# Layer norm of batches 2 and 3 placed earlier, and GpSimd's weight scaling in two instructions

## The chip, the cores and the metric

One Trainium2 chip, one core of it. The metric is the device time of one execution in microseconds (us), as the median of the runs. Engines in the rows: PE (TensorE matmul), PEld (TensorE weight load), DVE (VectorE), ACT (ScalarE), POOL (GpSimd), SP (SyncE, which issues most of the DMAs; SPq is its queue).

## The reference

```
x: (4, 512, 256) f32                    # B, T, D
xn = (x - mean(x)) / sqrt(var(x) + 1e-5)
q, k, v = xn @ Wq.T, xn @ Wk.T, xn @ Wv.T       # 16 heads of 16
w = softmax(q k^T / 4 + causal mask)
s = (w v) @ Wo.T
gate = silu(xn @ Wg.T); up = xn @ Wu.T          # Wg, Wu: 704 x 256, (wq - 128) * scale
g = silu((gate * up) @ Wd.T)                    # Wd: 256 x 704, (wq - 128) * scale
out = x + s * g
```

## The kernel before

The four batches of x run through one pipeline. All products that need fp32's precision are made of three passes of rounded halves (`split3`: high x high, high x low, low x high), so nearly every operand exists as a high part (rounded by ACT) and a low part (the rest, subtracted by DVE or POOL).

The order of work on each engine is written out by hand in five tables, TENSOR, SCALAR, VECTOR, GPSIMD and SYNC. An entry such as `max0.5` is the sixth unit of kind `max` in batch 0. Each engine works its table off in order; semaphores hold an instruction until its inputs are there. So an entry that waits holds everything behind it on its engine. The entries that matter here:

- Layer norm of batch b: `lxb.0` (SP, L345) loads 512 KB of x into `xin`, of which there is one; it waits until the batch before is normalised. `bnb.0` to `bnb.3` (DVE, L1033) take statistics, `momb.0` (DVE, L1066) means and variances, `rootb.0` to `rootb.3` (POOL, L1006 to L1015, 16 tiny instructions, each waiting for the one before) the inverse root, `xnb.0` to `xnb.3` (ACT, L758) write `xn`, of which there is one too; `t` (PE, L487) transposes it, `xhi` and `xlo` split it. Batch 0 has a road of its own, on DVE alone.
- Attention: `qk` (PE) projects, `qhi` and `qlo` split, `st` (SP, L374 and L380) stores the parts in a scratch in DRAM, `ld` (SP, L392 and L394) loads them back in another packing into `qp` and `kp`. `m` (PE, L581) makes scores for the row maxima, `max` (DVE, L1119) takes them, `shift` (DVE, L1133 and L1135) splits a group's maxima into a rounded part and a rest in `cn`, `c` (PE, L588) transposes `cn`, `ccp` (ACT, L821) copies it out of PSUM, `crow` (SP, L407) writes it into rows of `qp`. Then `s` (PE, L604) makes the scores less the maximum, `exp` (ACT, L870), `mask` (POOL, L988), `pv` (PE, L620).
- Feed-forward: `gu` (PE, L426 to L428 with `guh`), `tanh` and `up` (ACT), `gate` (DVE, L1093), `hid` (POOL, L959), `hhi` (ACT, L801), `hlo` (POOL, L966), `dn` (PE). Their weights for `dn` are loaded by `lwd`, made ready by `wds` (L946) and `wdc` (L952) on POOL, and split by `wdh` (ACT, L896) and `wdl` (DVE, L1243 and L1245).
- `lr` (SP, L366) loads x again for the residual, 512 KB into `xr`.

A PSUM bank is named behind the @ in TENSOR, and a unit of PE waits until the last user of its bank is through (`take`).

Of the kernel before, what the change touches and what calls it, by code (L numbers as in the profile page):

```python
# [70 lines left out]
up1.5 hhi1.4 zcp0.3 exp1.0 vcp1.0 hhi1.5 vcp1.1 zhi0.1 ccp1.1 xhi2.0 exp1.1 exp1.2 exp1.3 xhi2.1 fth1.0 exp1.4
qhi2.0 exp1.5 zcp1.0 exp1.6 exp1.7 qhi2.1 ccp1.2 exp1.8 exp1.9 qhi2.2 exp1.10 zcp1.1 exp1.11 exp1.12 qhi2.3
exp1.13 exp1.14 fth1.1 ccp1.3 zhi1.0 tanh2.0 up2.0 hhi2.0 tanh2.1 up2.1 tanh2.2 up2.2 hhi2.1 hhi2.2 exp1.15
tanh2.3 zcp1.2 exp1.16 exp1.17 exp1.18 up2.3 exp1.19 xn3.0 xn3.1 xn3.2 xn3.3 ccp2.0 hhi2.3 tanh2.4 up2.4 tanh2.5
up2.5 exp2.0 hhi2.4 zcp1.3 vcp2.0 ccp2.1 hhi2.5 vcp2.1 zhi1.1 xhi3.0 xhi3.1 qhi3.0 exp2.1 exp2.2 exp2.3 fth2.0
exp2.4 exp2.5 qhi3.1 qhi3.2 zcp2.0 exp2.6 exp2.7 fth2.1 ccp2.2 qhi3.3 tanh3.0 up3.0 exp2.8 exp2.9 hhi3.0 ccp2.3
exp2.10 tanh3.1 zcp2.1 exp2.11 exp2.12 up3.1 exp2.13 exp2.14 hhi3.1 exp2.15 tanh3.2 up3.2 zcp2.2 exp2.16 exp2.17
exp2.18 exp2.19 tanh3.3 up3.3 hhi3.2 ccp3.0 hhi3.3 zhi2.0 zcp2.3 exp3.0 vcp3.0 vcp3.1 exp3.1 ccp3.1 zhi2.1
exp3.2 tanh3.4 exp3.3 exp3.4 up3.4 exp3.5 ccp3.2 hhi3.4 tanh3.5 up3.5 zcp3.0 exp3.6 exp3.7 hhi3.5 exp3.8 exp3.9
exp3.10 ccp3.3 zcp3.1 exp3.11 exp3.12 exp3.13 fth3.0 exp3.14 zhi3.0 exp3.15 zcp3.2 exp3.16 exp3.17 exp3.18  # L80
# [8 lines left out]
max1.4 max1.5 shift1.0 gate1.4 max1.6 max1.7 gate1.5 max1.8 max1.9 norm0.3 shift1.1 hst1.0 zlo0.1 xlo2.0 max1.10
max1.11 xlo2.1 max1.12 u1.0 qlo2.0 max1.13 max1.14 shift1.2 norm1.0 qlo2.1 max1.15 qlo2.2 fin0.0 max1.16 max1.17  # L90
max1.18 norm1.1 qlo2.3 bn3.0 bn3.1 bn3.2 bn3.3 max1.19 mom3.0 shift1.3 u1.1 fin0.1 zlo1.0 gate2.0 max2.0 max2.1
max2.2 gate2.1 gate2.2 max2.3 max2.4 max2.5 gate2.3 shift2.0 norm1.2 max2.6 max2.7 gate2.4 max2.8 max2.9 gate2.5
shift2.1 norm1.3 hst2.0 zlo1.1 xlo3.0 xlo3.1 qlo3.0 u2.0 max2.10 qlo3.1 max2.11 qlo3.2 max2.12 max2.13 max2.14
# [1198 lines left out]
```

## Time and profile before

| | |
|---|---|
| median of 3 runs | 296.73 us (294.91 to 300.1) |
| the profiled execution | 300.1 us, its span 298.3 us |
| PE busy | 280.6 us, 94% of the span |
| DVE, ACT, POOL busy | 208.7, 176.7 and 136.5 us |
| mean granted clock of TensorE | 0.975 |

The span runs from the first to the last instruction; the time has 1.8 us more around it. The profiled execution is the longest of the three.

### The profile page before, as it was taken

How to read it: one execution, taken by the hardware profiler on the slowest of the kernel's cores; microseconds unless marked ns; L12 is line 12 of the kernel's file. 1: busy time of each engine (PE TensorE's matmuls, PEld its weight loads, DVE VectorE, ACT ScalarE, POOL GpSimd, SP SyncE). 2: the span in 40 equal slices, each digit the busy share in tenths (PEclk: the TensorE clock that was granted, in tenths of full speed). 3: DMA queues.
4: the chain of work that ended last, by engine and by line, in shares of the span. 5: the costliest groups of instructions: out<-in, count | busy, mean ns of one | idle time of the engine just before them, and what ended most of it. 6: DMA issues, size and time to landing. Idle time of an engine off the chain costs nothing.

```text
span 298.3 us, 5990 instructions
## 1 busy us (share of the span) xinstructions
PE 280.6 (94%) x2102; PEld 208.4 (70%) x2102; DVE 208.7 (70%) x722; ACT 176.7 (59%) x260; POOL 136.5 (46%) x244
## 2 busy tenths in 40 slices
...
PEclk9999999795799999999999999999999999999999
...
GB/s 266 184 3 39 167 164 136 178 211 141 191 108 189 28 0 2 7 2 79 188 199 241 190 28 2 4 70 164 193 166 156 2 3 40 74 24 121 2 0 73
DMA packets 20529, 30.09 MB, mean 101 GB/s; under 512 B 2308, under 2 KB 10116, under 8 KB 20500
## 3 DMA queue, kind: packets, MB, share of 16 engines
...
q10 hardware_dynamic: 452, 0.67, 0.6%
q8 instruction: 17, 0.28, 0.4%
q14 instruction: 12, 0.10, 0.1%
...
## 4 chain that ended last, share of the span: by engine, by line
PE 58%; DVE 24%; DMA 7%; ACT 5%; issue 3%; SPq 1%; POOL 1%; ACTq 0%; DVEq 0%
PE ps L426 12%; DVE ps L1119 12%; PE ps L427 10%; PE ps L428 10%; PE ps L620 7%; PE ps L604 6%; PE ps L581 6%; DMA kp<-qk_scratch 4%; ACT pt L870 3%; DVE mx L1119 2%; DMA qk_scratch<-hid 2%; PE ps L670 2%; DVE cn L1135 1%; DMA xin<-in_x 1%; DVE gul L1230 1%
## 5 line engine op out<-in xcount | busy, mean ns | idle before, releaser
L1119 DVE CUSTOM_DVE_ANT_0 ps<-ps,later 128x512 f32<-128x512 f32 (+3 forms) x256 | 117.1, 525 | 24.3 <-PE ps L581 24.0
L870 ACT ACTIVATE pt<-ps 128x1024 f32<-128x1024 f32 x80 | 78.9, 1030 | 9.5 <-PE ps L604 9.0
L988 POOL TENSOR_SCALAR_AFFINE_SELECT pt<-pt 128x256 f32<-128x256 f32 (+1 forms) x112 | 47.2, 438 | 77.5 <-ACT pt L870 76.8
L959 POOL TENSOR_TENSOR hid<-hid 128x512 f32<-128x512 f32 (+1 forms) x24 | 30.8, 1286 | 33.7 <-DVE hid L1093 20.5
L426 PE MATMUL ps<-xh,guh 128*128 128x512 f32 x88 | 38.0, 432 | 1.3 <-ACT ctr L821 1.1
L1119 DVE DVE_READ_ACCUMULATOR2_ANT mx<- 128x1 f32 x256 | 36.1, 141 | 0.0
L427 PE MATMUL ps<-xl,guh 128*128 128x512 f32 x88 | 35.3, 402 | 0.0
L620 PE MATMUL ps<-pt,vt 128*17 128x512 f32 (+3 forms) x480 | 35.2, 434 | 0.1
L428 PE MATMUL ps<-xh,gul 128*128 128x512 f32 x88 | 35.2, 400 | 0.0
L604 PE MATMUL ps<-qp,kp 50*128 50x512 f32 (+3 forms) x256 | 33.1, 351 | 2.1 <-ACT pt L870 1.8
L581 PE MATMUL ps<-kp,qp 48*128 48x512 f32 (+3 forms) x256 | 31.4, 343 | 1.2 <-DMA kp<-qk_scratch 0.9
L604 PEld LDWEIGHTS ps<-qp,kp 50*128 50x128 f32 x256 | 20.1, 185 | 14.3 <-issue 7.3
L966 POOL TENSOR_TENSOR hl<-hid,hh 128x512 fp32r<-128x512 f32 x20 | 25.7, 1289 | 7.9 <-ACT hh L801 7.7
L581 PEld LDWEIGHTS ps<-kp,qp 48*128 48x128 f32 x256 | 21.2, 190 | 10.3 <-issue 7.6
L620 PEld LDWEIGHTS ps<-pt,vt 128*17 128x17 f32 x480 | 12.6, 97 | 21.0 <-issue 16.1
L426 PE MATMUL ps<-wdh,hh 128*128 128x256 f32 x80 | 24.0, 300 | 0.0
L837 ACT COPY zbuf<-ps 128x512 f32<-128x512 f32 x15 | 8.8, 587 | 25.1 <-PE ps L620 22.7
L428 PE MATMUL ps<-wdh,hl 128*128 128x256 f32 x80 | 22.6, 282 | 0.0
L427 PE MATMUL ps<-wdl,hh 128*128 128x256 f32 x80 | 22.6, 282 | 0.0
L782 ACT ACTIVATE hid<-ps,hsg 128x512 f32<-128x512 f32 (+1 forms) x24 | 16.4, 684 | 10.4 <-PE ps L428 5.1
L426 PEld LDWEIGHTS ps<-xh,guh 128*128 128x128 f32 x88 | 17.1, 195 | 7.6 <-ACT ctr L821 1.5
L1093 DVE SCALAR_TENSOR_TENSOR hid<-hid,ps 128x512 f32<-128x512 f32 (+1 forms) x24 | 16.3, 682 | 7.3 <-ACT hid L782 7.3
...
## 6 DMA issues: line engine op xcount, KB each, us to landing
...
```

The costliest lines, as they stand in the source:

```text
L426: nc.tensor.matmul(dst, lh, rh, start=start, stop=False)
L427: nc.tensor.matmul(dst, lh, rl, start=False, stop=False)
L428: return nc.tensor.matmul(dst, ll, rh, start=False, stop=stop)
L581: mm = nc.tensor.matmul(ps[:, base + e, c:c + w], qp[part, place(b, half), col, i * P:(i + 1) * P], kp[part, place(b, half), col, 0:w], st ...
L604: mm = nc.tensor.matmul(ps[:, base + e, c:c + T - j * P], kp[part, place(b, half), col, j * P:(j + 1) * P], qp[part, place(b, half), col, ...
L620: mm = nc.tensor.matmul(ps[32 * a:32 * a + HD + 1, bank, j * P:], vt[:, j, GH * g + a, :], pt[:, pair_slot(n + kk) + e, c:c + T - j * P], ...
L782: nc.scalar.activation(hid[part, m % 2, 0, :], ps[part, BANK["gu", b, 2 * m], :], ACT.Tanh, scale=hsg[part, m:m + 1]).then_inc(tanh_done, 1)
L870: nc.scalar.activation(pt[:, at:at + 2, :], ps[:, base:base + 2, :], ACT.Exp, scale=SCALE).then_inc(exp_done, 1)
L959: nc.gpsimd.tensor_tensor(a, a, hid[part, m % 2, 1, :], ALU.mult).then_inc(h_done, 1)
L966: nc.gpsimd.tensor_tensor(hl[:, m, :], hid[:, m % 2, 0, :], hh[:, m, :].bitcast(F32), ALU.subtract).then_inc(hlo_done, 1)
L988: mm = nc.gpsimd.affine_select(out=diag, in_=diag, compare_op=ALU.is_ge, fill=0.0, base=0, pattern=[[0, diag.shape[1]], [1, P]], channel_m ...
L1119: mm = nc.vector.tensor_tensor_reduce(part, part, later[:, T - w:], -1.0, HUGE, ALU.add, ALU.min, mx[:, n % 2, to:to + 1])
```

## The change

Four edits:

1. In the tables, the layer norm of batch 2 (`lx2`, `bn2`, `mom2`, `root2`, `xn2`) moves from batch 1's attention into batch 0's, and that of batch 3 from the end of batch 1 to where batch 2's was or ahead of it. On SP `lr0.0` moves too, from behind `crow0.3` to behind `st0.3`. PE's table stays as it is.
2. `wds` and `wdc`, six instructions each of 128x256, become one each of 128x1536; `wdh`'s wait is for 1 in place of 6.
3. `shift`'s first instruction is a `tensor_copy` in place of an add of zeros.
4. `qk0.1` doesn't wait for `xlo_done` any more (`qd0.0`, ahead of it on PE, waits for the same value).

```diff
@@ SCALAR, two of the lines
-vcp0.0 hhi0.4 tanh0.5 up0.5 vcp0.1 xhi1.0 xhi1.1 exp0.0 ccp0.1 exp0.1 hhi0.5 exp0.2 qhi1.0 qhi1.1 exp0.3 exp0.4
+vcp0.0 hhi0.4 tanh0.5 up0.5 vcp0.1 xhi1.0 xhi1.1 xn2.0 exp0.0 ccp0.1 exp0.1 hhi0.5 exp0.2 qhi1.0 qhi1.1 exp0.3
+exp0.4 xn2.1 xn2.2 exp0.5 xn2.3 woh0.0 exp0.6 exp0.7 exp0.8 exp0.9 qhi1.2 ccp0.2 qhi1.3 wdh0.0 zcp0.0 ccp0.3
+tanh1.5 up1.5 hhi1.4 zcp0.3 exp1.0 vcp1.0 hhi1.5 vcp1.1 zhi0.1 ccp1.1 xhi2.0 exp1.1 exp1.2 exp1.3 xhi2.1 xn3.0
+xn3.1 xn3.2 xn3.3 fth1.0 exp1.4 qhi2.0 exp1.5 zcp1.0 exp1.6 exp1.7 qhi2.1 ccp1.2 exp1.8 exp1.9 qhi2.2 exp1.10
@@ VECTOR, one of the lines
-qlo0.2 max0.0 gate0.0 max0.1 max0.2 gate0.1 qlo0.3 gate0.2 max0.3 max0.4 gate0.3 shift0.0 gate0.4 max0.5 max0.6
+qlo0.2 max0.0 gate0.0 max0.1 max0.2 gate0.1 qlo0.3 gate0.2 bn2.0 bn2.1 bn2.2 bn2.3 mom2.0 max0.3 max0.4 gate0.3
@@ GPSIMD, the first line
-root1.0 root1.1 root1.2 root1.3 hid0.0 hlo0.0 hid0.1 hlo0.1 hid0.2 hlo0.2 hid0.3 hid0.4 hlo0.3 hlo0.4 hid0.5
+root1.0 root1.1 root1.2 root1.3 hid0.0 hlo0.0 hid0.1 hlo0.1 hid0.2 root2.0 root2.1 hlo0.2 hid0.3 root2.2 hid0.4
@@ SYNC
-lx1.0 st0.1 st0.2 ld0.0 ld0.1 ld0.2 st0.3 crow0.0 ld0.3 crow0.1 lwo0.0 lwd0.0 st1.0 st1.1 lx2.0 ld1.0 crow0.2
-st1.2 ld1.1 st1.3 crow0.3 lr0.0 ld1.2 ld1.3 crow1.0 crow1.1 st2.0 crow1.2 st2.1 lx3.0 ld2.0 st2.2 so0.0 ld2.1
+lx1.0 st0.1 st0.2 lx2.0 ld0.0 ld0.1 ld0.2 st0.3 lr0.0 crow0.0 ld0.3 crow0.1 lwo0.0 lwd0.0 st1.0 st1.1 lx3.0
+ld1.0 crow0.2 st1.2 ld1.1 st1.3 crow0.3 ld1.2 ld1.3 crow1.0 crow1.1 st2.0 crow1.2 st2.1 ld2.0 st2.2 so0.0 ld2.1
@@ project_qk
-                if c == (0 if b else 1):
+                if b and c == 0:
                     pe.wait_ge(xlo_done, KD * (b + 1))
@@ round_d
-                act_e.wait_ge(wd_scaled, HT)
+                act_e.wait_ge(wd_scaled, 1)
@@ shift_d, scale_d
-                for m in range(HT):
-                    part = raw_d[:, m * D:(m + 1) * D]
-                    nc.gpsimd.tensor_scalar(part, part.bitcast(I32), -ZERO_POINT, None, ALU.add).then_inc(wd_shifted, 1)
+                nc.gpsimd.tensor_scalar(raw_d, raw_d.bitcast(I32), -ZERO_POINT, None, ALU.add).then_inc(wd_shifted, 1)
-                for m in range(HT):
-                    part = raw_d[:, m * D:(m + 1) * D]
-                    pool.wait_ge(wd_shifted, m + 1)
-                    nc.gpsimd.tensor_tensor(part, part, sdb[:], ALU.mult).then_inc(wd_scaled, 1)
+                pool.wait_ge(wd_shifted, 1)
+                raw_d3 = raw_d.rearrange("p (m n) -> p m n", m=HT)
+                nc.gpsimd.tensor_tensor(raw_d3, raw_d3, sdb[:].rearrange("p (o n) -> p o n", o=1).to_broadcast([P, HT, D]),
+                                        ALU.mult).then_inc(wd_scaled, 1)
@@ shift
-                zeros = cn[:, 32:48].rearrange("p (r a) -> p r a", r=2)
-                nc.vector.tensor_tensor(parts[:, :, 0, :].bitcast(F32R), mg, zeros, ALU.add).then_inc(cn_done, 1)
+                nc.vector.tensor_copy(parts[:, :, 0, :].bitcast(F32R), mg).then_inc(cn_done, 1)
```

What stands in a row on SP in batch 0, before and then now. The stores are `st0.1` (L374) and `st0.2` (L380), the packed loads `ld0.0` (into `qp`) and the first of `ld0.1` (into `kp`), and L345 is a load of x:

```order
L374 DMA qk_scratch<-xr 4x16x512 x4
L380 DMA qk_scratch<-u 8x16x512 x2
L392 DMA qp<-qk_scratch 32x2x512
L394 DMA qp<-qk_scratch 16x2x512
L392 DMA qp<-qk_scratch 32x2x512
L394 DMA qp<-qk_scratch 16x2x512
L392 DMA kp<-qk_scratch 32x2x512
```

```order
L374 DMA qk_scratch<-xr 4x16x512 x4
L380 DMA qk_scratch<-u 8x16x512 x2
L345 DMA xin<-in_x 128x4x256
L392 DMA qp<-qk_scratch 32x2x512
L394 DMA qp<-qk_scratch 16x2x512
L392 DMA qp<-qk_scratch 32x2x512
L394 DMA qp<-qk_scratch 16x2x512
L392 DMA kp<-qk_scratch 32x2x512
```

The load of batch 2's x moved between the stores and the packed loads of batch 0. On DVE a little later, before and now: `gate0.1` (L1093), `qlo0.3` (L1080), `gate0.2`, then the maxima `max0.3` (L1119). Lines behind L949 stand two or three lower in the changed kernel, so L1033 is L1031 there:

```order
L1093 SCALAR_TENSOR_TENSOR hid<-hid,ps 128x512
L1080 TENSOR_TENSOR hh<-ps,pt 128x512
L1093 SCALAR_TENSOR_TENSOR hid<-hid,ps 128x512
L1119 ISA ps,mx<-ps,later 128x384
L1119 ISA mx 128x1
```

```order
L1091 SCALAR_TENSOR_TENSOR hid<-hid,ps 128x512
L1078 TENSOR_TENSOR hh<-ps,pt 128x512
L1091 SCALAR_TENSOR_TENSOR hid<-hid,ps 128x512
L1031 BN_STATS stats<-xin 128x6 x4
L1064 BN_AGGR mv<-stats 128x2 x4
L1117 ISA ps,mx<-ps,later 128x384
L1117 ISA mx 128x1
```

The statistics of batch 2 now stand between `gate0.2` and `max0.3`. On ACT late in batch 1, before and now: `exp1.19` (L870), the normalising of batch 3 (L758), `ccp2.0` (L821), `hhi2.3` (L801) and `tanh2.4` (L782):

```order
L870 ACTIVATE pt<-ps 128x1024
L758 ACTIVATE xn<-xin,shf,nw 128x256 x4
L821 CAST ctr<-ps 32x128
L801 CAST hh<-hid 128x512
L782 ACTIVATE hid<-ps,hsg 128x512
```

```order
L870 ACTIVATE pt<-ps 128x1024
L821 CAST ctr<-ps 32x128
L801 CAST hh<-hid 128x512
L782 ACTIVATE hid<-ps,hsg 128x512
```

The normalising of batch 3 is gone from there; it stands behind `xhi2.1` now.

## Rows read from the trace of the kernel before

**Rows 1.** The page: the span, busy time, granted clock in 40 slices, chain by engine

```profile
span 298.3 us, 5990 instructions
...
PE 280.6 (94%) x2102; PEld 208.4 (70%) x2102; DVE 208.7 (70%) x722; ACT 176.7 (59%) x260; POOL 136.5 (46%) x244
...
PEclk9999999795799999999999999999999999999999
...
PE 58%; DVE 24%; DMA 7%; ACT 5%; issue 3%; SPq 1%; POOL 1%; ACTq 0%; DVEq 0%
```

**Rows 2.** PE, timeline: start us, us, engine, line, operation, operands, count, [idle before <-releaser]

```profile
42.24 0.30 PE L588 MATMUL ps<-ident,cn 128*128 128x128 f32 x1 [0.67 <-DVE cn L1135]
...
42.47 0.73 PE L581 MATMUL ps<-kp,qp 48*128 48x512 f32 x4
...
52.86 0.33 PE L588 MATMUL ps<-ident,cn 128*128 128x128 f32 x1 [1.47 <-DVE xl L1074]
...
65.95 0.92 PE L604 MATMUL ps<-qp,kp 50*128 50x384 f32 x6 [1.12 <-ACT pt L870]
...
69.40 0.47 PE L588 MATMUL ps<-ident,cn 128*128 128x128 f32 x1
...
153.92 0.30 PE L588 MATMUL ps<-ident,cn 128*128 128x128 f32 x1 [0.71 <-DVE cn L1135]
...
161.13 0.96 PE L581 MATMUL ps<-kp,qp 48*128 48x512 f32 x8 [0.92 <-DMA kp<-qk_scratch]
...
178.62 0.51 PE L426 MATMUL ps<-xh,guh 128*128 128x512 f32 x1 [1.06 <-ACT ctr L821]
```

**Rows 3.** Windows: length, busy PE, PEld, DVE, ACT, POOL; granted clock, DMA share, GB/s

```profile
25.00:33.00 8.00, 7.75 (x39) 6.01 (x38) 6.53 (x20) 5.55 (x10) 2.58 (x2) 1.00 0.32 66
37.00:43.00 6.00, 5.33 (x27) 3.77 (x25) 5.66 (x20) 3.34 (x6) 3.69 (x4) 1.00 0.97 178
58.00:60.00 2.00, 2.00 (x15) 1.57 (x15) 1.27 (x4) 1.89 (x3) 0.31 (x1) 0.98 1.07 356
68.50:78.70 10.20, 10.08 (x29) 7.24 (x30) 8.74 (x32) 3.64 (x5) 8.93 (x15) 0.51 0.75 162
142.00:152.00 10.00, 10.00 (x98) 7.42 (x97) 7.99 (x31) 5.89 (x7) 4.22 (x8) 1.00 0.97 196
```

**Rows 4.** DVE, timeline, columns as in rows 2

```profile
36.99 0.57 DVE L1119 CUSTOM_DVE_ANT_0 ps<-ps,later 128x384 f32<-128x384 f32 x1 [1.75 <-PE ps L581]
...
40.82 1.27 DVE L1135 TENSOR_TENSOR cn<-mx,cn 128x16 f32<-128x16 f32 x1
...
68.14 0.28 DVE L1135 TENSOR_TENSOR cn<-mx,cn 128x16 f32<-128x16 f32 x1
...
150.33 1.41 DVE L1033 BATCH_NORM_STATS2 stats<-xin 128x6 f32<-128x256 f32 x4 [0.99 <-DMA xin<-in_x]
```

**Rows 5.** POOL and ACT, timeline

```profile
40.78 1.28 POOL L959 TENSOR_TENSOR hid<-hid 128x512 f32<-128x512 f32 x1 [0.88 <-DVE hid L1093]
...
176.36 2.10 ACT L758 ACTIVATE xn<-xin,shf,nw 128x256 f32<-128x256 f32 x4
```

**Rows 6.** SP's queue, timeline: stores of batch 0, the first packed load

```profile
27.16 2.38 SPq L380 DMA_DIRECT2D qk_scratch<-u  x2
...
30.37 2.82 SPq L392 DMA_DIRECT2D qp<-qk_scratch  x1
```

**Rows 7.** Time to landing: the three x loads of L345

```profile
DMA to landing us min/median/max: 5.9/9.1/9.4
```

**Rows 8.** Time to landing: L394 as issued at 36.52, last of the packed loads

```profile
DMA to landing us min/median/max: 5.7/5.7/5.7
```

**Rows 9.** Groups by form: count | busy us, mean ns | idle before

```profile
L1066 DVE BATCH_NORM_AGGREGATE mv<-stats 128x2 f32<-128x6 f32 x12 | 1.1, 156 | 0.0
...
L946 POOL TENSOR_SCALAR zbuf<-zbuf 128x256 f32<-128x256 int32 x6 | 4.9, 852 | 0.0
L952 POOL TENSOR_TENSOR zbuf<-zbuf,sdb 128x256 f32<-128x256 f32 x6 | 4.2, 729 | 0.0
```

More of the change, by code:

```diff
@@ L71 @@
[L71 to L80, printed above, removed]
@@ new lines @@
+xn3.1 xn3.2 xn3.3 fth1.0 exp1.4 qhi2.0 exp1.5 zcp1.0 exp1.6 exp1.7 qhi2.1 ccp1.2 exp1.8 exp1.9 qhi2.2 exp1.10
+zcp1.1 exp1.11 exp1.12 qhi2.3 exp1.13 exp1.14 fth1.1 ccp1.3 zhi1.0 tanh2.0 up2.0 hhi2.0 tanh2.1 up2.1 tanh2.2
+up2.2 hhi2.1 hhi2.2 exp1.15 tanh2.3 zcp1.2 exp1.16 exp1.17 exp1.18 up2.3 exp1.19 ccp2.0 hhi2.3 tanh2.4 up2.4
+tanh2.5 up2.5 exp2.0 hhi2.4 zcp1.3 vcp2.0 ccp2.1 hhi2.5 vcp2.1 zhi1.1 xhi3.0 xhi3.1 qhi3.0 exp2.1 exp2.2 exp2.3
+fth2.0 exp2.4 exp2.5 qhi3.1 qhi3.2 zcp2.0 exp2.6 exp2.7 fth2.1 ccp2.2 qhi3.3 tanh3.0 up3.0 exp2.8 exp2.9 hhi3.0
@@ L82 @@
+ccp2.3 exp2.10 tanh3.1 zcp2.1 exp2.11 exp2.12 up3.1 exp2.13 exp2.14 hhi3.1 exp2.15 tanh3.2 up3.2 zcp2.2 exp2.16
+exp2.17 exp2.18 exp2.19 tanh3.3 up3.3 hhi3.2 ccp3.0 hhi3.3 zhi2.0 zcp2.3 exp3.0 vcp3.0 vcp3.1 exp3.1 ccp3.1
+zhi2.1 exp3.2 tanh3.4 exp3.3 exp3.4 up3.4 exp3.5 ccp3.2 hhi3.4 tanh3.5 up3.5 zcp3.0 exp3.6 exp3.7 hhi3.5 exp3.8
+exp3.9 exp3.10 ccp3.3 zcp3.1 exp3.11 exp3.12 exp3.13 fth3.0 exp3.14 zhi3.0 exp3.15 zcp3.2 exp3.16 exp3.17
+exp3.18 fth3.1 exp3.19 zca3.3 zcb3.3 zha3.1 zhb3.1
 """
@@ L89 @@
[L89 to L93, printed above, removed]
@@ new lines @@
+shift0.0 gate0.4 max0.5 max0.6 max0.7 max0.8 max0.9 gate0.5 shift0.1 xlo1.0 xlo1.1 hst0.0 qlo1.0 qlo1.1 max0.10
+max0.11 max0.12 wol0.0 max0.13 max0.14 shift0.2 max0.15 max0.16 qlo1.2 max0.17 max0.18 qlo1.3 bn3.0 bn3.1 bn3.2
+bn3.3 wdl0.0 max0.19 mom3.0 shift0.3 norm0.0 gate1.0 norm0.1 u0.0 zlo0.0 gate1.1 max1.0 u0.1 gate1.2 max1.1
+max1.2 gate1.3 max1.3 norm0.2 max1.4 max1.5 shift1.0 gate1.4 max1.6 max1.7 gate1.5 max1.8 max1.9 norm0.3
+shift1.1 hst1.0 zlo0.1 xlo2.0 max1.10 max1.11 xlo2.1 max1.12 u1.0 qlo2.0 max1.13 max1.14 shift1.2 norm1.0 qlo2.1
@@ new lines @@
+max1.15 qlo2.2 fin0.0 max1.16 max1.17 max1.18 norm1.1 qlo2.3 max1.19 shift1.3 u1.1 fin0.1 zlo1.0 gate2.0 max2.0
+max2.1 max2.2 gate2.1 gate2.2 max2.3 max2.4 max2.5 gate2.3 shift2.0 norm1.2 max2.6 max2.7 gate2.4 max2.8 max2.9
+gate2.5 shift2.1 norm1.3 hst2.0 zlo1.1 xlo3.0 xlo3.1 qlo3.0 u2.0 max2.10 qlo3.1 max2.11 qlo3.2 max2.12 max2.13
+max2.14 norm2.0 shift2.2 max2.15 max2.16 max2.17 u2.1 qlo3.3 max2.18 gate3.0 max2.19 shift2.3 fin1.0 max3.0
+max3.1 gate3.1 max3.2 norm2.1 max3.3 max3.4 max3.5 max3.6 max3.7 gate3.2 shift3.0 max3.8 gate3.3 max3.9 max3.10
```

27 lines of the change are left out of this document (10 added, 17 removed).

## The prediction, made before the changed kernel ran

> **What bounds the kernel now.** I read the page first. TensorE (PE) is busy for 280.6 of 298.3 us, DVE for 208.7, and the chain of work that ended last gives PE 58%, DVE 24% and DMA 7% [rows 1]. So an edit can only buy time by removing idle time of PE, 17.7 us in all, over half of it at the two ends of the span, which the change doesn't touch. Then I read the timeline of PE for the idle time ahead of an instruction. Ahead of the places near the change it is 0.67, 1.47, 1.12, 0.71, 0.92 and 1.06 us [rows 2]. Three of these lie in 150 to 180 us, where layer-norm work of batch 3 stands: those are what the change can win. The others lie in 40 to 70 us, where layer-norm work of batch 2 will now stand: those are what it can make worse. Last I read the granted clock: it drops to its lower level (1.2 GHz, granted 0.5) twice, once for a part of 52 to 60 us and once from 68.5 to 78.7 us, each time within some 3 us of a wait of PE's of over 1 us [rows 1 to 3]. At half speed 10.2 us cost up to 5.1 us.
>
> The sum is made on the profiled execution, 300.1 us with a span of 298.3. It is the longest of the three runs shown (median 296.73), so I add the difference to the median.
>
> **The change, part by part.**
>
> *The tail of batch 1 loses the statistics of batch 3.* Before, DVE waits 0.99 us for `xin`, then works 1.41 us on `bn3` [rows 4] and 4 x 0.156 = 0.6 us on `mom3` (pipelined 0.4) [rows 9], all ahead of `shift1.3`, for which PE waits 0.71 us at 153.92 [rows 2]. 2.8 us leave DVE's path, so the whole 0.71 goes. Gain 0.7.
>
> *`lx3` leaves SP's queue ahead of batch 2's packed loads.* Its 0.52 MB stood in front of `ld2.0` and `ld2.1` in a stretch in which the DMA engines are busy for 0.97 of the time at 196 GB/s [rows 3]. PE waits 0.92 us at 161.13 for the last of these loads [rows 2]. PE itself arrives 0.7 earlier now, so the wait would grow to 1.6; the transfer removed is worth 0.52 MB / 196 GB/s = 2.7 us of that queue. So all 0.92 goes, and nothing replaces it. Gain 0.9.
>
> *`xn3` and `root3` leave ACT and POOL at 163 to 178 us.* `xn3` is 2.10 us on ACT [rows 5] and stands directly ahead of `ccp2.0`, for which PE waits 1.06 us at 178.62 [rows 2]. Gone. `xn3` now stands ahead of `fth1.0` and `exp1.4` at 128 us, where PE doesn't wait; I cost it at nothing, because ACT idles there, and at 0.3 us if that cover is thin. Gain 1.1, less 0 to 0.3.
>
> Together at most 2.7 us; I take 2.5 and keep 1.6 to 2.7 for the range, since a wait that was second may come to stand first.
>
> *`lx2`, `bn2`, `mom2` and `root2` enter batch 0.* This is the costly part. `lx2` (0.52 MB) now stands between `st0.2` and `ld0.0`. SP is through with `st0.2` at 27.16 + 2.38 = 29.5 us. The next issue, at 30.37, was held for 2.82 us, up to 33.2 [rows 6], while the DMA engines were busy for only 0.32 of the time [rows 3]: the queue is blocked at its head by the small stores of `st0.1`, not by bandwidth. So `lx2` is issued at 29.5, but I expect it to move only from 33 us on. When does it land? The three x loads took 5.9, 9.1 and 9.4 us [rows 7]: 35.4 at the earliest, 39.0 at the latest; with about 4.5 us from 33.2 on (the shortest, 5.9, less what it may have stood in the queue) it is 37.7, which I take, as the blocked issue is the nearest row. From there `bn2` 1.41 and `mom2` 0.4 to 0.6 give 39.6 us for the start of `max0.3`, which started at 36.99 [rows 4]: 2.6 us later (0.3 to 3.9). DVE has an idle 1.75 us ahead of it [rows 4], already in that sum. From 37 us on DVE is busy for 5.66 of 6 us [rows 3] up to `shift0.0`, on which PE waits at 42.24 already [rows 2]. So PE waits 2.6 us longer there.
>
> The other road to the same place are the packed loads. The last load of half 0 was issued at 36.52 and took 5.7 us [rows 8], so it landed at 42.2 us; `m0.5` started on PE at 42.47 [rows 2]. The loads have no slack at all. 0.52 MB ahead of them in the queue costs 0.52/356 = 1.5 us at the best rate of a stretch, which is also one of x rows (58 to 60 us), and 0.52/178 = 2.9 us at the rate of 37 to 43 us [rows 3]. So `m0.5` waits 1.3 to 2.7 us longer by this road. The two roads run side by side and the longer counts. Loss 2.5, range 1.3 to 3.9. Nothing behind it gives this back by itself: DVE is the engine that PE waits for until 52.86, where 1.47 us of idle time stay as they are.
>
> `root2` waits on POOL for `mom2`, with `hlo0.2`, `hid0.3` and through them `tanh0.4` behind it. `hlo0.2` comes 2.6 + 1.7 us late, `tanh0.4` with it, but `gate0.4` stands on DVE behind the delayed `shift0.0` and so isn't later than that. Nothing to add. `xn2.0` ahead of `exp0.0` (0.6 us on ACT) meets a stretch in which PE waits for DVE; `xn2.1` to `xn2.3` stand around `exp0.5`, whose bank PE takes 2 us later. `lx3` takes the old place of `lx2` and waits for `xn2.3`, some 2 us longer, with batch 1's packed loads behind it, which PE wants only a whole feed-forward stage later. `lr0` ahead of `ld0.3` adds a transfer in front of half 1's loads, for which PE shows no wait [rows 2]. Both cost nothing while that cover lasts, and up to 1 us otherwise.
>
> *`wds` and `wdc` as one instruction each.* POOL's six of 0.852 us (and six of 0.729) [rows 9]: a product 512 wide takes 1.28 [rows 5] and one 256 wide 0.729, so 0.55 us per 256 columns plus some 0.18 fixed: six in one take about 3.5 us for `wdc` and 4 for `wds`, 1.4 us less in all. `wdl0.0` on DVE stands behind other work of DVE. Gain nothing.
>
> *`shift` with a copy in place of the add of zeros.* Sixteen instructions of about 0.17 us, now about 0.17 us. Nothing. *The wait removed from `project_qk`* was met long before. Nothing.
>
> **A lock between DVE and POOL.** `shift`'s second instruction, L1135, lasts 1.27 us at 40.82 and ends just with POOL's `hid` product (40.78 + 1.28) [rows 4, 5]; beside the six short ones of `wds` it lasted 0.28 us at 68.14 [rows 4]. The Trainium skill (SBUF — State Buffer, "Who interferes with whom") says that a DVE instruction with two SBUF inputs and a GpSimd instruction that reads SBUF exclude one another for a whole instruction, and that a `tensor_copy` in a 2-port mode takes the pair as well. The first row agrees with it; the second is shorter than the rule would make it. By the rule a single `wds` of about 4 us would hold `shift0.2` to its end.
>
> **The sum.** +2.5 - 2.5 + 0.2 (a small share of the lock) = +0.2 us: 296.73 + 0.2, say 297.0 us.
>
> **Rivals.**
> 1. *Slower: the new wait takes the clock with it.* PE's queue is empty from about 41.5 us. With the loss above it stands still for 3.3 us in one piece, longer than any wait here, and the waits ahead of both drops were shorter (1.47 and 1.12, each with a shorter one close by) [rows 2]. If the clock falls there for as long as in 68.5 to 78.7 us, that is up to 5.1 us, less the 2.1 us or so that PE idles around 52.86 anyway: +3.0. With `lx2` at its late end (+1.4) it is +4.6, 301.3 us; only where the later drop grows too does it pass 302.7. It decides from an idle stretch of PE above some 2 us near 42 us. Against it: PE is busy without a gap before. 299.5 to 302 us.
> 2. *Faster: `lx2` lands in time.* If twelve idle DMA engines carry it past the blocked ones, it lands at 35.4 us, `bn2` fits into DVE's idle 1.75 us, and only the packed loads' 1.3 us are lost: 296.7 + 1.3 - 2.7 = 295.3. If one of the two drops of the clock goes as well, because the work falls otherwise, up to 5 us more: 290 to 295.
> 3. *The lock holds `shift0.2` for all of `wds`.* At 68.14 with about 2.7 us left of a 4 us instruction. L1135 ended at 68.42 and PE took its result at 69.40 [rows 2, 4], so 1.0 us is free and 1.5 us reach PE: 298.5 us.
> 4. *The change does nothing where it should win:* PE's three waits at 150 to 180 us are replaced by others. Then only the loss is left: 299.2 us.
>
> **How the numbers follow.** Forecast 0.42, rival 1 0.20, rival 2 0.20 (half of it with a better clock), rival 3 0.10, rival 4 0.08. The runs of the kernel before alone spread from 294.91 to 300.1, and 2% (5.9 us) is about what a measurement here can tell from no change. 80% lie between 291.5 and 302.0. Faster by over 2% (under 290.8) needs the clock's help on top of the gain: 0.11. Slower by over 2% (above 302.7) is rival 1 at its end with something more: 0.11. Within: 0.78.
>
> **What would show it.** Right: the last x load of batch 0 lands at 36 to 39 us, PE's wait ahead of its first `L588` is about 3 us instead of 0.67, the packed loads land near 44 us, and PE shows no wait for `shift1.3`, for batch 2's packed loads and for `ccp2.0`. A DVE instruction of `shift` of over 2 us beside `wds` would be rival 3; a third low stretch of the clock at 43 to 55 us rival 1. I am wrong if the x load passes the stores, or if PE's idle time at 150 to 180 us stays at 2.7 us.

## The result, and the profile after

| | before | after |
|---|---|---|
| median of 3 runs | 296.73 us (294.91 to 300.1) | 302.75 us (302.47 to 303.03) |
| profiled execution, its span | 300.1, 298.3 us | 302.35, 300.6 us |

The medians of three runs differ by 6.0 us. The ratio after to before takes in more runs of after, up to 304.75 us: 1.0261, 95% interval 1.0205 to 1.0318, which is 7.7 us (6.1 to 9.4). After is slower either way. The forecast was 297.0 us with a range up to 302.0. The ratios are of fast runs alone, while before's profiled execution, at 300.1 us, is a slow one. So the two profiles differ by 2.3 us only; the experiments below, each timed beside before on one chip, divide the rest.

The page of after answers to [rows 1]. PE is busy for 4.2 us less and yet the span is longer, so idle time of PE has grown by 6.5 us. The mean granted clock is 0.975 in both profiles:

```profile
span 300.6 us, 5978 instructions
...
PE 276.4 (92%) x2102; PEld 206.3 (69%) x2102; DVE 211.2 (70%) x722; ACT 176.5 (59%) x260; POOL 134.8 (45%) x234
...
PEclk9999995999699999999999999999999999999998
...
PE 62%; DVE 27%; DMA 5%; issue 2%; SPq 2%; ACT 0%; ACTq 0%
```

The timeline of PE answers to [rows 2]:

```profile
48.64 0.45 PE L588 MATMUL ps<-ident,cn 128*128 128x128 f32 x1 [7.17 <-DVE cn L1132]
...
60.91 0.33 PE L588 MATMUL ps<-ident,cn 128*128 128x128 f32 x1 [1.48 <-DVE xl L1072]
...
77.48 0.45 PE L588 MATMUL ps<-ident,cn 128*128 128x128 f32 x1 [1.70 <-DVE cn L1132]
...
158.65 0.27 PE L588 MATMUL ps<-ident,cn 128*128 128x128 f32 x1
```

The first transpose of `cn` waits 7.17 us where it waited 0.67, and starts 6.4 us later. The third waits 1.70 us where it waited for nothing. The one at 158.65, which waited 0.71 us, waits for nothing now. Windows (columns of [rows 3]) show the same:

```profile
25.00:33.00 8.00, 7.74 (x39) 6.01 (x38) 6.53 (x20) 5.56 (x10) 2.59 (x2) 1.00 0.34 70
37.00:43.00 6.00, 4.47 (x22) 3.30 (x18) 1.30 (x4) 1.61 (x3) 0.77 (x1) 1.00 1.01 193
43.00:48.00 5.00, 0.00 (x0) 0.00 (x0) 4.93 (x24) 1.26 (x2) 3.27 (x8) 0.84 0.95 180
48.00:54.80 6.80, 6.16 (x29) 4.83 (x30) 4.95 (x15) 1.97 (x4) 4.25 (x8) 0.62 0.53 160
...
156.00:184.00 28.00, 28.00 (x186) 21.07 (x185) 18.64 (x66) 15.59 (x26) 15.50 (x18) 1.00 0.54 140
```

In 37 to 43 us DVE is busy for 1.30 us (before 5.66), in 43 to 48 us PE for nothing, and from there to 54.8 us PE is granted 0.62 of its clock. From 156 to 184 us PE has no gap: none of the three late waits is there. (Not all of that is the change's doing, as copy_only shows below.)

What DVE waited for (its timeline, answering to [rows 4]), with the lock further down:

```profile
41.70 1.40 DVE L1031 BATCH_NORM_STATS2 stats<-xin 128x6 f32<-128x256 f32 x4 [6.55 <-DMA xin<-in_x]
...
43.44 0.54 DVE L1117 CUSTOM_DVE_ANT_0 ps<-ps,later 128x384 f32<-128x384 f32 x1
...
74.42 2.55 DVE L1130 CAST cn<-mx 128x16 fp32r<-128x16 f32 x1
77.00 0.33 DVE L1132 TENSOR_TENSOR cn<-mx,cn 128x16 f32<-128x16 f32 x1
```

POOL's two large instructions stand in the place of the twelve of [rows 9]:

```profile
72.84 4.11 POOL L944 TENSOR_SCALAR zbuf<-zbuf 128x1536 f32<-128x1536 int32 x1
...
77.63 3.48 POOL L949 TENSOR_TENSOR zbuf<-zbuf,sdb 128x1536 f32<-128x1536 f32 x1
```

SP's queue, answering to [rows 6]: the load of x takes the held place.

```profile
27.08 2.52 SPq L380 DMA_DIRECT2D qk_scratch<-u  x2
29.64 3.03 SPq L345 DMA_DIRECT2D xin<-in_x  x1
```

Its time to landing (answering to [rows 7], and this one alone), and below it that of the last packed load of half 0, issued at 37.22 (answering to [rows 8]):

```profile
DMA to landing us min/median/max: 12.0/12.0/12.0
```

```profile
DMA to landing us min/median/max: 8.6/8.6/8.6
```

So x lands at 41.7 us (29.64 + 12.0; the landing row is rounded), and the packed loads at 37.22 + 8.6 = 45.8 us against 42.2. PE, which started `m0.5` at 49.02, did not wait for these: DVE's lateness covers them.

### The profile page after: what moved, and what is told of

The parts are those of the page before. It is cut to its first block, busy times and chain, and to the rows that moved or that the text cites. A ratio compares the mean times of both kernels' runs of the same rounds, so it can differ in the third digit from the quotient of the medians.

```text
span 300.6 us, 5978 instructions
## 1 busy us (share of the span) xinstructions
PE 276.4 (92%) x2102; PEld 206.3 (69%) x2102; DVE 211.2 (70%) x722; ACT 176.5 (59%) x260; POOL 134.8 (45%) x234
## 4 chain that ended last, share of the span: by engine, by line
PE 62%; DVE 27%; DMA 5%; issue 2%; SPq 2%; ACT 0%; ACTq 0%
PE ps L426 13%; DVE ps L1117 13%; PE ps L428 11%; PE ps L427 11%; PE ps L604 8%; PE ps L620 7%; PE ps L581 6%; DMA xin<-in_x 5%; DVE mx L1117 2%; PE ps L670 2%; DVE cn L1132 1%; DVE stats L1031 1%; PE ps L677 1%; DVE cn L1130 1%; DVE gul L1227 1%
## 5 line engine op out<-in xcount | busy, mean ns | idle before, releaser
L870 ACT ACTIVATE pt<-ps 128x1024 f32<-128x1024 f32 x80 | 78.9, 1030 | 8.3 <-PE ps L604 8.0
L426 PE MATMUL ps<-xh,guh 128*128 128x512 f32 x88 | 36.9, 419 | 0.3 <-DVE u L1078 0.3
L620 PE MATMUL ps<-pt,vt 128*17 128x512 f32 (+3 forms) x480 | 35.2, 434 | 0.1
L428 PE MATMUL ps<-xh,gul 128*128 128x512 f32 x88 | 34.5, 392 | 0.0
L427 PE MATMUL ps<-xl,guh 128*128 128x512 f32 x88 | 34.4, 390 | 0.0
L782 ACT ACTIVATE hid<-ps,hsg 128x512 f32<-128x512 f32 (+1 forms) x24 | 16.4, 685 | 16.3 <-POOL hl L964 9.4
## 6 DMA issues: line engine op xcount, KB each, us to landing
xin<-in_x SPq DMA_DIRECT2D x3, 512.0 KB, 10.2
```

The costliest lines, as they stand in the source:

```text
L426: nc.tensor.matmul(dst, lh, rh, start=start, stop=False)
L427: nc.tensor.matmul(dst, lh, rl, start=False, stop=False)
L428: return nc.tensor.matmul(dst, ll, rh, start=False, stop=stop)
L620: mm = nc.tensor.matmul(ps[32 * a:32 * a + HD + 1, bank, j * P:], vt[:, j, GH * g + a, :], pt[:, pair_slot(n + kk) + e, c:c + T - j * P], ...
L782: nc.scalar.activation(hid[part, m % 2, 0, :], ps[part, BANK["gu", b, 2 * m], :], ACT.Tanh, scale=hsg[part, m:m + 1]).then_inc(tanh_done, 1)
L870: nc.scalar.activation(pt[:, at:at + 2, :], ps[:, base:base + 2, :], ACT.Exp, scale=SCALE).then_inc(exp_done, 1)
```

## The experiments

Fifteen kernels ran, in five groups; those of a group share one chip with runs of the kernel before, whose medians were 296.72, 296.75, 296.91, 297.05 and 297.62 us. Each ratio and difference to before below is to the runs of its own group.

**Which of the edits loses?** Three kernels take the change apart.

```diff
 order_only: after's five tables and its edit 4, the rest as before
 fuse_only:  before, with wds and wdc as one instruction each
 copy_only:  before, with
-                nc.vector.tensor_tensor(parts[:, :, 0, :].bitcast(F32R), mg, zeros, ALU.add)
+                nc.vector.tensor_copy(parts[:, :, 0, :].bitcast(F32R), mg)
```

> The tables of the change alone, with the six-part weight scaling and the add of zeros as before. My theory: two mechanisms cost the time, the late x load of batch 2 (DVE held 6.6 us ahead of the statistics, PE idle 7.2 us at its first L588) and the lock (a copy of 2.55 us beside the one long shift of the weights, PE idle 1.7 us at 77 us). This kernel keeps the first and not the second: PE idle near 7 us at the first L588, L1133 and L1135 near 68 to 76 us at 0.2 to 0.8 us each, 301.0 to 302.0 us. Rival, the order costs all of it: 302.7. Rival, the two long instructions cost most: 298.

> The kernel before with the weight scaling in one instruction each, nothing else. If the lock holds any DVE instruction of shift with two SBUF inputs, L1133 or L1135 near 68 us lasts 2 to 3 us, DVE is that much late and PE about 1 to 1.5 us: 297.5 to 298.5 us. If only the copy is held (it takes a port that the add doesn't), both stay under 0.4 us and the time stays at 296 to 297.

> The kernel before with the copy in place of the add of zeros in shift, nothing else. Theory: sixteen instructions of the same 0.17 us; beside the six short weight instructions the copy can be held for what is left of one, up to 0.85 us, which the free 1.0 us behind it covers: 296 to 297 us. Rival: it is held in more places, each time a mask runs on GpSimd, and costs 1 us or more.

order_only: 302.81 us (301.14 to 303.32), ratio 1.0192 [1.0131, 1.0253]. fuse_only: 297.54, ratio 1.0049 [1.0008, 1.0089]. copy_only: 297.69, ratio 1.0046 [1.0009, 1.0082]. The tables are the loss: order_only came out at its first rival's 302.7. The other two expectations give 297.5 to 298.5, which fuse_only met, and 296 to 297, which copy_only passed by 0.7 us. PE's timeline of order_only has the wait, and the second transpose behind it:

```profile
48.74 0.44 PE L588 MATMUL ps<-ident,cn 128*128 128x128 f32 x1 [6.99 <-DVE cn L1135]
...
60.93 0.33 PE L588 MATMUL ps<-ident,cn 128*128 128x128 f32 x1 [1.48 <-DVE xl L1074]
```

fuse_only shows that the add of zeros is held too, beside POOL's 4.11 us instruction, so its second theory, that only the copy is held, is wrong (timelines of POOL, DVE and PE):

```profile
66.82 4.11 POOL L944 TENSOR_SCALAR zbuf<-zbuf 128x1536 f32<-128x1536 int32 x1
...
68.41 1.66 DVE L1131 TENSOR_TENSOR cn<-mx,cn 128x16 fp32r<-128x16 f32 x1
...
70.42 0.44 PE L588 MATMUL ps<-ident,cn 128*128 128x128 f32 x1 [0.66 <-DVE cn L1133]
```

In copy_only, beside six short instructions, the copy is not held:

```profile
68.22 0.17 DVE L1132 CAST cn<-mx 128x16 fp32r<-128x16 f32 x1
68.43 0.28 DVE L1134 TENSOR_TENSOR cn<-mx,cn 128x16 f32<-128x16 f32 x1
```

So the 1.0 us that copy_only's median lies above before has no hold there to show for it, and stays open; the interval of its ratio begins at 1.0009.

**Is it SP's queue that makes x late?** x2_act_queue issues the load on ACT's queue; x2_first leaves it on SP's, ahead of the stores.

```diff
 x2_act_queue: SYNC without lx2.0; SCALAR: ... xn1.3 lxa2.0 tanh0.0 ...
 x2_first:
-lx1.0 st0.1 st0.2 lx2.0 ld0.0
+lx1.0 lx2.0 st0.1 st0.2 ld0.0
```

> The changed kernel with one edit: the x load of batch 2 is issued on ScalarE's DMA queue, right behind the normalising of batch 1 (about 27 us), and not on SP's behind the stores. If the head of SP's queue (the small stores) makes it late, it lands within 4 to 6 us, by 33 us, statistics fit into DVE's idle time, PE's wait at the first L588 falls to 0.7 to 2 us, and the time to 295 to 298 us. If the DMA engines themselves are the limit, it lands no earlier than 38 us and the time stays above 300.

> Edit: after, with lx2.0 ahead of st0.1 and st0.2 on SP's queue, right behind lx1.0.
> Theory, the landing of x at 41.7 us is set by the stores st0.1 and st0.2 that are issued ahead of it (they load a few of the DMA engines, and x is spread over all of them): x then lands 8 to 9.5 us after its issue as the other loads of x did (9.1, 9.4), at 35 to 37 us, VectorE's wait falls from 6.55 to under 2 us, and the time is 297 to 299.5 us; the stores are late instead by about 2 us.
> Rival, x is slow at this place whatever goes ahead of it (the loads of weights and the packed tiles share the engines): it lands after 39 us, and the time stays above 300 us.

x2_act_queue: 300.29 us, ratio 1.0115 [1.0055, 1.0175]. Issued at 26.70 us, x still lands 11.3 us later:

```profile
38.07 1.41 DVE L1035 BATCH_NORM_STATS2 stats<-xin 128x6 f32<-128x256 f32 x4 [3.05 <-DMA xin<-in_x]
```

The second case of the expectation came about: a landing no earlier than 38 us and a time above 300. SP's queue is not the cause, or not alone. But the DMA engines were not all at their limit either: of the 16 increments of x's semaphore, twelve had come by 30.2 us and the last four at 35.7 to 38.0. So four of sixteen shares were behind.

x2_first: 301.68 us, ratio 1.0158 [1.0102, 1.0214]. SP's queue, and the landing of the load at its head:

```profile
26.86 0.38 SPq L345 DMA_DIRECT2D xin<-in_x  x1
27.29 3.55 SPq L374 DMA_DIRECT2D qk_scratch<-xr  x4
```

```profile
DMA to landing us min/median/max: 3.6/3.6/3.6
```

Ahead of the stores x takes 3.6 us, less than I expected; behind them 12.0. Yet the time hardly falls. PE's wait has moved to the packed loads, which neither theory for this kernel foresaw:

```profile
42.29 0.30 PE L588 MATMUL ps<-ident,cn 128*128 128x128 f32 x1 [0.81 <-DVE cn L1132]
...
46.08 1.22 PE L581 MATMUL ps<-kp,qp 48*128 48x512 f32 x4 [3.49 <-DMA kp<-qk_scratch]
```

**Is DVE's wait the loss, or the place of the load?** bn_late moves the users of x back and leaves the load; load_only does to before nothing but the move of the load.

```diff
 bn_late, against after:
   VECTOR  bn2.* mom2.0 from behind gate0.2 to behind hst0.0
   GPSIMD  root2.* to behind mask0.3;  SCALAR  xn2.* to behind woh0.0
 load_only, against before:
-st0.2 ld0.0 ... st1.1 lx2.0 ld1.0
+st0.2 lx2.0 ld0.0 ... st1.1 ld1.0
```

> Edit: after, with only the consumers of x of batch 2 moved back: bn2 and mom2 behind hst0.0 on VectorE, root2 behind mask0.3 on GpSimd, xn2 behind woh0.0 on ScalarE. The load lx2.0 stays where the change put it, ahead of the packed loads on SP's queue, and these still land late (45.9 us in after, 42.2 before).
> Theory, VectorE's wait of 6.55 us for x is the loss of batch 0: the first transpose of the sums then no longer waits 7.17 us, at most the lateness of the packed loads (3.7 us) shows in part; the time is 295.5 to 298.5 us, what is left being the held copy and the gains of the late waits.
> Rival, the packed loads that were moved behind the load of x cost as much: scores of the second group start 3.7 us late or more, and the time stays at 300 us or above.

> Edit: the kernel before, with lx2.0 alone moved on SP's queue behind st0.2 (ahead of the packed loads), and all that uses x of batch 2, and all of batch 3, left in its old place.
> Theory, the load of x costs by itself where it goes ahead of the packed loads, as x2_first (PE waited 3.49 us for them) and bn_late (2.83 us) showed: the packed loads of the first half land 3 to 4 us late (45 to 46 us), PE waits 2.5 to 3.5 us for them before the scores at 43 us, and the time is 299 to 301 us, though no engine waits for x itself.
> Rival, the packed loads wait for VectorE's or GpSimd's part of the change and not for the load: PE's wait there stays under 1 us and the time is within 1 us of before.

bn_late: 307.86 us, ratio 1.0359 [1.0308, 1.041], far above the theory; its rival said 300 or above. Its timeline shows two losses, one of them of my making: `root2`, now behind `mask0.3`, found its input ready, but its 16 tiny instructions, each waiting for the one before, took POOL from 65.03 to 69.5 us, and the mask that PE needed next stood behind them.

```profile
45.73 1.22 PE L580 MATMUL ps<-kp,qp 48*128 48x512 f32 x4 [2.83 <-DMA kp<-qk_scratch]
...
70.22 4.47 PE L619 MATMUL ps<-pt,vt 128*17 128x512 f32 x32 [3.34 <-POOL pt L985]
```

It cannot price DVE's wait. load_only prices the place of the load: 302.36 us (302.15 to 302.78), ratio 1.0184 [1.0142, 1.0226], 5.45 us over before, though no engine waits for x at that place. PE's timeline, then a window of the profile with the clock:

```profile
42.19 0.30 PE L588 MATMUL ps<-ident,cn 128*128 128x128 f32 x1 [0.67 <-DVE cn L1135]
46.35 1.22 PE L581 MATMUL ps<-kp,qp 48*128 48x512 f32 x4 [3.87 <-DMA kp<-qk_scratch]
58.38 0.33 PE L588 MATMUL ps<-ident,cn 128*128 128x128 f32 x1 [1.47 <-DVE xl L1074]
```

```profile
44.00:51.00 7.00, 4.64 (x22) 3.80 (x24) 2.70 (x8) 1.15 (x3) 1.26 (x1) 0.51 0.49 134
42.20:58.40 16.20, 10.86 (x64) 8.34 (x64) 10.38 (x38) 5.77 (x11) 5.45 (x5) 0.79 0.58 126
```

The same 64 matmuls in the kernel before:

```profile
42.20:52.90 10.70, 9.16 (x64) 6.89 (x64) 10.35 (x38) 5.73 (x11) 5.45 (x5) 1.00 0.60 146
```

From the first transpose to the second it takes 16.19 us instead of 10.62: 3.87 us of wait and 10.86 - 9.16 = 1.70 us because PE was granted 0.51, its lower level of 1.2 GHz, behind the wait. 5.57 us in all, and 5.45 in the medians.

**Would a later load do?** mended puts it behind `st0.3`, with six parts and the add of zeros; mended_both has the large instructions and the copy.

```diff
 mended, against bn_late
-lx1.0 st0.1 st0.2 lx2.0 ld0.0 ld0.1 ld0.2 st0.3 lr0.0 crow0.0
+lx1.0 st0.1 st0.2 ld0.0 ld0.1 ld0.2 st0.3 lx2.0 crow0.0       (lr0.0 behind crow0.3)
```

> Edit: the tables of bn_late, with lx2.0 on SP's queue behind st0.3 (so behind the first three packed loads and the store of the second group) and lr0.0 back behind crow0.3; the shift and scale in six parts and the add of zeros as before. So batch 2's x is early by half a batch only where nothing waits for it, and batch 3's is early as in after.
> Theory, the three late waits that the change removed (0.71, 0.92 and 1.06 us before 153.92, 161.13 and 178.62 us) are its whole gain and do not need the loss at batch 0: 294.2 us (293 to 295.5).
> Rival, the gains show only as slack, since PE is granted its lower clock or waits elsewhere for what it won: 296 to 297.5 us.

> Edit: mended with the one-piece shift and scale on GpSimd and the copy in place of the add of zeros, as in after.
> Theory, the copy beside the one 4.11 us instruction is held 2.5 us and PE waits 1 to 1.7 us for it: 0.8 to 1.7 us over mended.
> Rival, VectorE has slack at the place and nothing shows: within 0.4 us of mended.

303.29 us, ratio 1.0207 [1.016, 1.0255], and 302.26 us, ratio 1.0169 [1.0109, 1.0229]: both expectations failed. The wait for packed loads is gone (`L587` starts at 42.25 as before), but the same `root2`, from 60.51 to 65.4 us on POOL, stands in front of the masks again:

```profile
66.16 4.43 PE L619 MATMUL ps<-pt,vt 128*17 128x512 f32 x32 [4.67 <-POOL pt L987]
```

With this wait in front the two kernels do not tell the lock's price: PE waits 1.70 us for the copy in mended_both, and its median is 1.0 us lower all the same.

**What are the late gains, and the lock, worth alone?**

```diff
 late_half, against before (batch 2 untouched)
   SYNC    lx3.0 behind crow1.0;   VECTOR  bn3.* mom3.0 behind shift1.2
   GPSIMD  root3.0 root3.1 behind mask1.10, root3.2 root3.3 behind mask1.14
   SCALAR  xn3.0 xn3.1 behind zhi1.0, xn3.2 xn3.3 behind hhi2.0
 late_half_both: and one-piece wds, wdc, and the copy
```

> Edit: the kernel before, with batch 3's start alone earlier and batch 2's untouched: lx3.0 behind crow1.0 on SP's queue, bn3 and mom3 behind shift1.2 on VectorE, root3 behind mask1.10 and mask1.14 on GpSimd, xn3 behind zhi1.0 and hhi2.0 on ScalarE.
> Theory, the gains of the change are at 150 to 180 us and need nothing of batch 0: the waits before 153.92, 161.13 and 178.62 us (2.69 us in all) shrink to under 1 us, and the time is 294.2 us (293 to 295.5), faster than both kernels.
> Rival, the three waits are not independent (the work moved away lets the engines meet the next operand as late): under 0.7 us is won, 296 us or above.

> Edit: late_half with the one-piece shift and scale on GpSimd and the copy in place of the add of zeros, as in after.
> Theory, the copy is held beside the one 4.11 us instruction (2.55 us in after, against 1.66 us of the add of zeros in fuse_only): PE waits 1.5 to 1.8 us for it before the transpose at 69 us, and the time is 1.2 to 2.2 us above late_half.
> Rival, VectorE has slack there and the wait is won back by the half batch that follows: within 0.6 us of late_half.

late_half: 295.17 us (293.46 to 297.76, 10 runs), ratio 0.9945 [0.9902, 0.9988]. It has the lowest median of all, under both kernels, and its interval lies just under 1: the version to keep, though a gain this far under 2% is small beside the scatter. None of the three waits is left:

```profile
138.00:174.00 36.00, 36.00 (x267) 26.78 (x267) 26.54 (x95) 22.77 (x35) 21.75 (x40) 1.00 0.65 161
```

They were 2.69 us in before's profile; the medians show 1.74, and their interval (0.4 to 2.9 us) holds both. The lower figure has a reason in the rows. copy_only leaves batch 3 where it was, and of the three waits it has one in full. These are the same three places in its PE timeline:

```profile
153.15 0.30 PE L588 MATMUL ps<-ident,cn 128*128 128x128 f32 x1 [0.21 <-DVE cn L1134]
...
159.36 0.91 PE L581 MATMUL ps<-kp,qp 48*128 48x512 f32 x6
...
176.82 0.50 PE L426 MATMUL ps<-xh,guh 128*128 128x512 f32 x1 [1.06 <-ACT ctr L821]
```

The 0.71 us is 0.21 and the 0.92 us is gone, with nothing of batch 3 moved. fuse_only, load_only and split_only (below) leave batch 3 alone too. They wait 0.40, 0.28 and 0.67 us at the first place, nothing, nothing and 0.25 at the second, and 1.06 to 1.07 at the third. So only the third wait, for `ccp2.0`, is a steady one, and in these four kernels 1.3 to 2.0 us in all was there to win.

late_half_both: 296.28 us, ratio 0.9963 [0.9934, 0.9993], 1.1 us above late_half, with ranges that overlap; the rows are plainer. In DVE's and PE's timelines:

```profile
67.89 2.55 DVE L1130 CAST cn<-mx 128x16 fp32r<-128x16 f32 x1
...
70.94 0.45 PE L588 MATMUL ps<-ident,cn 128*128 128x128 f32 x1 [1.70 <-DVE cn L1132]
```

In late_half the same matmul starts at 67.89 and waits 0.20 us.

**Is it the shape of the stores?** Each store of `st0.1` has 64 partitions, as 4 x 16 in DRAM. Split into 16 stores, once with the load of x on ACT's queue (x2_act_split), once without any other edit (split_only), once in after (after_split), and once with six parts and the add of zeros (split_six_parts).

```diff
-                            sp.dma_start(qk_dram[0, row, 0, 4:8, s], stage(b, c)[s][64 * row:64 * row + 64]
+                            for a in range(4):
+                                lo = 64 * row + 16 * a
+                                sp.dma_start(qk_dram[0, row, 0, 4 + a, s], stage(b, c)[s][lo:lo + 16]
```

> Edit: x2_act_queue, with each of the four stores of st0.1 (64 partitions, its outer dimension 4) written as four stores of 16 partitions each, 16 stores in all for the same bytes, and the waits that count them raised to match.
> In x2_act_queue x of batch 2 was issued on ScalarE's queue at 26.70 us and landed 11.3 us later at a DMA share of 0.52 to 0.60, while in x2_first, issued ahead of the stores, it took 3.6 us.
> Theory, the four stores keep a few DMA engines busy for long and x has a share on each of those: with the stores spread over all engines x lands 3.5 to 6 us after its issue, at 30 to 33 us, and VectorE's wait of 3.05 us for it goes. SP needs up to 5 us longer for the 16 issues, so the packed loads land later and TensorE waits for them in its place: the time is 300 to 304 us. An estimate after the Trainium skill (DMA: Bandwidth & Descriptors, on why a DMA increments its semaphore by 16) gives the same sign, since by it the number of engines of a DMA follows from its outer dimensions: 4 for these stores, 16 for x.
> Rival, x is held by the bytes of the stores or by the memory, however they are spread: it still lands 9 us or more after its issue.

> Edit: the kernel before, with the four stores of st0.1 written as 16 of 16 partitions each, nothing else. It tells whether x2_act_split won by the early start of batch 2 or by the spread stores alone.
> Theory, the stores hold only what is queued behind them on a few engines: the packed loads of before are issued 4 us later by SP but no longer stand behind the stores, and land within 1 us of 42.2 us, as in before: within 1 us of before.
> Rival, the spread stores are themselves the gain: 294.5 to 295.5 us, and the early start of batch 2 in x2_act_split costs what batch 3's wins.

> Edit: after, with st0.1's stores in 16 as in x2_act_split, and the load of x left on SP's queue behind st0.2.
> Theory, with the stores spread the load of x is no longer held: it is issued at about 33 us, behind 7.4 us of issues, and lands some 4 us later, at 37 us, for which VectorE waits 1 to 2 us; the packed loads are late by 1.5 to 2.5 us. TensorE's wait at batch 0 shrinks from 7.17 to 1.5 to 3 us: 297 to 300 us.
> Rival, the place on SP's queue ahead of the packed loads is what costs, whatever the stores do: 301 us or above.

> Edit: x2_act_split with GpSimd's shift and scale in six parts and the add of zeros, as in the kernel before.
> Theory, the wait of 1.71 us before the transpose at 70.22 us is the held copy and goes with it, as in late_half against late_half_both (1.1 us of median): 295.5 to 296 us, faster than the kernel before by over 1 us.
> Rival, the wait is taken by another operand: within 0.5 us of x2_act_split.

x2_act_split: 296.99 us, ratio 0.9976 [0.9942, 1.0011], 3.3 us under x2_act_queue by the medians of two chips, and below my 300 to 304. Issued at 26.79, x landed in

```profile
DMA to landing us min/median/max: 3.7/3.7/3.7
```

and PE waits little at batch 0, for `cn` and for the packed loads:

```profile
42.27 0.30 PE L590 MATMUL ps<-ident,cn 128*128 128x128 f32 x1 [0.82 <-DVE cn L1138]
43.25 0.74 PE L583 MATMUL ps<-kp,qp 48*128 48x512 f32 x4 [0.68 <-DMA kp<-qk_scratch]
```

So the four stores set x's landing in x2_act_queue: with them split x takes 3.7 instead of 11.3 us. The split changes two things at once, though: the bytes are spread over more engines, and nine of the 16 stores are issued only behind x. That the four stores sit on a part of the engines is seen from the semaphores of before and after: each has four increments that come as data lands, the last at 35.2 to 35.6 us. Each store of `st0.2` (256 KB, 8 x 16 in DRAM) has eight, the last at 38.0 to 38.4; a load of x has sixteen.

split_only: 297.74, ratio 1.0016 [0.998, 1.0053]; the split is no gain by itself. split_six_parts: 296.53, ratio 0.9995 [0.9959, 1.0031]; the wait of 1.71 us is gone, but its median is only 0.5 us under x2_act_split's, on another chip, and its ratio is not lower: the gain of over 1 us that I expected is not shown.

after_split: 304.15 us, ratio 1.0245 [1.0163, 1.0326]. Here the rival was right. SP's queue, and DVE:

```profile
32.67 0.59 SPq L345 DMA_DIRECT2D xin<-in_x  x1
33.31 1.41 SPq L394 DMA_DIRECT2D qp<-qk_scratch  x1
```

```profile
41.46 1.41 DVE L1033 BATCH_NORM_STATS2 stats<-xin 128x6 f32<-128x256 f32 x4 [6.47 <-DMA xin<-in_x]
```

The stores of `st0.1` are spread and SP isn't held, but the load is issued at 32.67 and takes 8.8 us. Two things could do that: the eight packed loads issued behind it, or the two stores of `st0.2`, which stand just ahead of it and are not split. The increments of x point at the stores: eight come at 36.3 to 36.4 us, 3.7 us after the issue, as fast as with nothing in the way, and eight at 38.7 to 41.4; the last of `st0.2`'s lands at 38.2. In after it is the same, eight at 35.5 to 35.8 us and eight at 37.7 to 41.7. And mended has the case without stores. There the load of batch 3's x is issued at 67.57 us, when all stores have landed (67.1), with four packed loads right behind it:

```profile
67.57 0.38 SPq L344 DMA_DIRECT2D xin<-in_x  x1
67.99 0.69 SPq L391 DMA_DIRECT2D qp<-qk_scratch  x1
```

```profile
DMA to landing us min/median/max: 4.1/4.1/4.1
```

So each of the two groups of stores is enough by itself to make x late: `st0.1` in x2_act_queue, `st0.2` in after_split. Packed loads behind x cost it little where there are four; what eight of them add is not shown, since no run splits `st0.2` too.

## Why the prediction was wrong

**What bounds the kernel** was read rightly. **Where the gains lie** was right for one wait of three. In after all three are absent. But the wait for the packed loads, 0.92 us in before's profile, is 0 to 0.25 in the four kernels that leave batch 3 alone, and the one for `shift1.3` is 0.21 to 0.67. The prediction took both from one execution. The gain is 1.7 us by late_half's median, where I took 2.5.

**The step that failed** is "When does it land?". I saw that the queue is held until 33.2 us (it was: 29.64 + 3.03 = 32.7), and then gave x "about 4.5 us", the shortest of [rows 7] less a guess. It took 9.0. The blocked head was put down to `st0.1` alone, and the two stores of `st0.2` to nothing, though x stands right behind them. Their last data land at 38.4 us, and eight of x's sixteen increments come late, at 37.7 to 41.7; the landing counts with the last one. (No run splits `st0.2`; that it is these stores rests on the increments and on mended.) The two other rows of that group, 9.1 and 9.4, were the nearest: both loads stand right behind stores of 256 KB, and in both eight increments come within 4.6 us and the rest up to 9.4. The row of 5.9 has no store ahead of it. 41.7 us lies outside the bounds, 35.4 to 39.0. With it `max0.3` starts at 43.44, not at 39.6, and PE waits 6.5 us more instead of 2.6.

**The other road**, the packed loads, was priced at 1.3 to 2.7 us by bytes over rate. By itself (load_only) it was 3.87 us of wait. Bytes over rate takes all engines to be free alike, and eight of them were not; how much of the rest that explains is not shown. With the clock behind it this term alone would have sunk the forecast: load_only is 5.5 us over before, and no engine waits for x in it.

**The clock** was the same mistake of bookkeeping in another form. Rival 1 had a point from which it decides, "above some 2 us near 42 us", and the forecast itself had PE idle for 3.3 us there. It belonged into the sum, not beside it. The drop came: granted clock 0.62 at 48 to 54.8 us in after, 0.51 at 44 to 51 us in load_only, 1.70 us there. The price of 3.0 was too high: the low stretch in load_only is some 7 us long, not 10.2, and PE idles in a part of it. That the result, 302.75, lies just above this rival's 299.5 to 302 is in part luck, since the longer wait made up for the lower price.

**The lock** (rival 3, given 0.10) was real as well: the copy held 2.55 us, PE waiting 1.70 us, about 1.1 us by the medians of late_half_both and late_half, whose ranges overlap; the sum had 0.2 for it. `wds` and `wdc` took 4.11 and 3.48 us (estimated: 4 and 3.5; the "1.4 us less in all" beside it should be 1.6 by [rows 9], and nothing hangs on it). The copy began 1.58 us into POOL's instruction (74.42 - 72.84) and ended with it, at 76.97 and 76.95 us. The add of fuse_only began 1.59 us in and ended 0.86 us before it, at 70.07 and 70.93. So the copy was held longer than the add. The Trainium skill (SBUF — State Buffer, "Who interferes with whom") has the one that came first keep the shared ports for its whole instruction; the copy agrees with that, the add does not.

**Rival 2** was half right: with x in time by ACT's queue and spread stores it is 296.99 us, not 290 to 295.3; in time alone (x2_first) it is 301.68, since the packed loads pay.

The sum by what was measured: the load alone +5.5 us; its users, held by DVE, PE's second transpose 60.93 us in order_only against 58.38 in load_only, +2.5; the late gains -1.7; the lock +1.1. That is +7.4, for +7.7 (6.1 to 9.4) by the ratio and +6.0 by the medians of three runs. Without the lock it is +6.3, for order_only's +5.7 (3.9 to 7.5) by its ratio. Both fit; that the medians of after and order_only are alike is within what a few runs scatter.
